# Output scaling, clipping, rounding and residual addition of the last stage on GpSimd instead of VectorE

## What was changed

The single buffer `y` becomes two. VectorE keeps only the pass that reads PSUM. The three scaling passes and the residual addition are issued on GpSimd, followed there by the store. The semaphore `y_read` tells that PSUM has been read, and `res_done` becomes two, one for each buffer.

```diff
-        y = sb("y", [128, GROUP, D])
+        y = two(sb, "y", [128, GROUP, D])
...
-                sp.wait_ge(res_done, atleast0(2 * i + b - 1))
+                sp.wait_ge(res_done[b], i)
                 sp.dma_start(h_again[b][:], src[2 * i + b]).then_inc(h_again_in[b], 16)
...
-            def store(i, b):
-                pool.wait_ge(res_done, 2 * i + b + 1)
-                pool.dma_start(dst[2 * i + b], res[b][:]).then_inc(stored[b], 16)
+            def output(i, b):
+                g = 2 * i + b
+                pool.wait_ge(y_read, g + 1)
+                pool.sem_inc(pool_fence)
+                nc.gpsimd.tensor_scalar(y[b][:], y[b][:], inv_out[:], 127.0, ALU.mult, ALU.min).then_inc(y_step, 1)
+                pool.wait_ge(y_step, 3 * g + 1)
+                pool.sem_inc(pool_fence)
+                nc.gpsimd.tensor_scalar(y[b][:], y[b][:], -128.0, MAGIC, ALU.max, ALU.add).then_inc(y_step, 1)
+                pool.wait_ge(y_step, 3 * g + 2)
+                pool.sem_inc(pool_fence)
+                nc.gpsimd.tensor_scalar(y[b][:], y[b][:], -MAGIC, s_out[:], ALU.add, ALU.mult).then_inc(y_step, 1)
+                pool.wait_ge(y_step, 3 * g + 3)
+                pool.wait_ge(h_again_in[b], 16 * (i + 1))
+                pool.wait_ge(stored[b], 16 * i)
+                pool.sem_inc(pool_fence)
+                nc.gpsimd.tensor_tensor(res[b][:], y[b][:], h_again[b][:], ALU.add).then_inc(res_done[b], 1)
+                pool.wait_ge(res_done[b], i + 1)
+                pool.sem_inc(pool_fence)
+                pool.dma_start(dst[g], res[b][:]).then_inc(stored[b], 16)
...
-                    pe.wait_ge(y_step, atleast0(4 * g - 3))
+                    pe.wait_ge(y_read, g)
...
-            def output(g, b, i, k):
...
+            def read_output(i, b):
+                dve.wait_ge(y_done, 2 * i + b + 1)
+                dve.wait_ge(res_done[b], i)
+                for t in range(GROUP):
+                    last = nc.vector.scalar_tensor_tensor(out=y[b][:, t, :], in0=y_ps[t][:, 0:D], scalar=y_scale[:],
+                                                          in1=b2[:], op0=ALU.mult, op1=ALU.add)
+                last.then_inc(y_read, 1)
...
-                    if f < 5 and not early:
-                        output(g - 2, b, i - 1, f)
+                    if f == 0 and not early:
+                        read_output(i - 1, b)
```

More of the change, by code:

```diff
@@ L1622, in ffn @@
             "normed_done", "turned", "hi_done", "rest_done", "mid_done", "lo_done"))
-        y_done, y_step, res_done = sem("y_done"), sem("y_step"), sem("res_done")
+        y_done, y_read, y_step, res_done = sem("y_done"), sem("y_read"), sem("y_step"), two(sem, "res_done")
         hid_done, gelu_done, quant_step, int_done = (sem(n) for n in (
             "hid_done", "gelu_done", "quant_step", "int_done"))
-        fence = sem("fence")
+        fence, pool_fence = sem("fence"), sem("pool_fence")
         block = ctx.enter_context(nc.Block())
@@ L1675, in _ @@
         def _(pool):
-            def store(i, b):
-                pool.wait_ge(res_done, 2 * i + b + 1)
-                pool.dma_start(dst[2 * i + b], res[b][:]).then_inc(stored[b], 16)
-            in_pairs(pool, STEPS, store)
+            def output(i, b):
[17 more added lines that the diff above has]
+                pool.dma_start(dst[g], res[b][:]).then_inc(stored[b], 16)
+            in_pairs(pool, STEPS, output)
             for b in range(2):
@@ L1865, in _ @@
             for b in range(2):
-                for k in range(5):
-                    output(STEPS - 2 + b, b, PAIR - 1, k)
+                read_output(PAIR - 1, b)
 def clear_semaphores(nc, numbers):
```

## The program it belongs to

```python
def _fq(x, scale, qmin, qmax):
    q = jnp.clip(jnp.round(x / scale), qmin, qmax) * scale
    return x + jax.lax.stop_gradient(q - x)

# x: layer-normed h, (64, 228, 192); W1 (768, 192), W2 (192, 768)
h1 = jnp.einsum('bsd,hd->bsh', x, _quant_weight(W1)) + b1
h1 = jax.nn.gelu(h1, approximate=False)
h1 = _fq(h1, s_gelu, -128.0, 127.0)
y = jnp.einsum('bsh,dh->bsd', h1, _quant_weight(W2)) + b2
y = _fq(y, s_out, -128.0, 127.0)
out = h + y
```

## Where the time went without the edit

| | us |
|---|---|
| median of three runs | 3022.05 |
| profiled execution | 3028.5 |
| its span | 3025.2 |
| PE busy | 2561.4 (85%) |
| DVE busy | 2329.0 (77%) |
| ACT busy | 1892.2 (63%) |
| POOL busy | 1203.4 (40%) |

### Its profile

How to read it: one execution, slowest core, us unless ns; L and a number is a source line. 1 busy time by engine, 2 the same in 40 slices (tenths; PEclk the granted TensorE clock), 3 DMA queues, 4 the chain that set the end, 5 groups by cost and what they waited for, 6 DMA issues and landing times. The chain is left out here.

```text
span 3025.2 us, 85961 instructions
## 1 busy us (share of the span) xinstructions
PE 2561.4 (85%) x28296; PEld 1475.3 (49%) x28296; DVE 2329.0 (77%) x4519; ACT 1892.2 (63%) x3844; POOL 1203.4 (40%) x2128
## 2 busy tenths in 40 slices
PE   7888888759999102999999999999999996877776
PEld 3444434336666001555555555555555553544454
DVE  7999999946666694777777777777777775888887
ACT  5656655513333001778888888888888873777776
POOL 0000000025555602767776777777677660000000
PEclk9888899879999555999999999999999997888898
DMA  2222222125544303777777777776777761122221
GB/s 71 63 64 64 66 64 62 59 81 138 138 137 133 87 0 88 165 170 171 176 175 170 170 179 170 171 180 171 170 177 174 170 163 41 59 70 71 80 75 63
DMA packets 323265, 355.14 MB, mean 117 GB/s; under 512 B 177610, under 2 KB 254507, under 8 KB 322956
## 3 DMA queue, kind: packets, MB, share of 16 engines
q0 software_dynamic: 138208, 181.82, 26.2%
q1 hardware_dynamic: 156252, 160.09, 18.5%
q10 hardware_dynamic: 28752, 12.56, 1.5%
HBM read 114.95 MB, written 70.39 MB: 61 GB/s over the span
## 5 line engine op out<-in xcount | busy, mean ns | idle before, releaser
L1251 POOL DMA_DIRECT2D d_by_query<-d_by_head x1536 | 888.2, 586 | 360.5 <-PE d_mix_ps L1312 297.4
L1492 DVE TENSOR_REDUCE d_low<-d_mix_ps 128x2 f32<-128x456 f32 x768 | 450.6, 627 | 340.4 <-PE d_mix_ps L1312 339.9
L1439 ACT ACTIVATE d_prob<-d_mix_ps,d_low 128x228 f32<-128x228 f32 x1536 | 565.8, 451 | 141.8 <-DVE d_low L1492 130.6
L1502 DVE COPY d_prob_t<-d_turn_ps 128x480 f32<-128x480 f32 x768 | 465.1, 647 | 2.2 <-PE d_turn_ps L1326 2.1
L1312 PE MATMUL d_mix_ps<-d_by_query,d_mix_w 64*64 64x456 f32 x3072 | 410.2, 570 | 9.3 <-DMA d_by_query<-d_by_head 7.1
L1431 ACT ACTIVATE d_by_head<-d_dots_ps 120x1368 f32<-120x1368 f32 x256 | 335.7, 1311 | 107.5 <-PE d_dots_ps L1297 107.2
L1703 PE MATMUL e_hid_ps<-e_part,e_w1q 96*128 96x384 bf16 x1368 | 291.4, 360 | 79.6 <-DVE e_part L1820 79.6
L1326 PEld LDWEIGHTS d_turn_ps<-d_ident,d_prob 60*128 60x128 f32 x6144 | 221.1, 138 | 279.0 <-issue 279.0
L1297 PE MATMUL d_dots_ps<-d_k_on,d_q_on 16*120 16x228 f32 x3072 | 272.8, 383 | 9.0 <-issue 5.8
L1326 PE MATMUL d_turn_ps<-d_ident,d_prob 60*128 60x60 f32 x6144 | 272.6, 229 | 2.0 <-issue 1.2
L650 POOL DMA_DIRECT2D s_gram<-b_gram x384 | 197.2, 514 | 177.2 <-DVE b_gram L796 130.3
(11 more groups left out here) (176 smaller groups left out, 4314.1 us busy)
## 6 DMA issues: line engine op xcount, KB each, us to landing
d_by_query<-d_by_head POOLq DMA_DIRECT2D x1536, 106.9 KB, 4.6
s_qk_t<-b_qk_t SPq DMA_DIRECT2D x64, 342.0 KB, 2.8
d_qk_t<-s_qk_t SPq DMA_DIRECT2D x64, 342.0 KB, 3.2
a_window<-windows SPq DMA_DIRECT2D x49, 306.0 KB, 2.8
a_patch_t<-patches_t SPq DMA_DIRECT2D x49, 256.0 KB, 2.9
e_h<-s_h SPq DMA_DIRECT2D x38, 288.0 KB, 3.5
e_h_again<-s_h SPq DMA_DIRECT2D x38, 288.0 KB, 2.9
out<-e_res POOLq DMA_DIRECT2D x38, 288.0 KB, 3.2
```

The lines of the kernel that those rows point to most:

```text
L1251: pool.dma_start(by_query[b][to:to + HG * (SUB - 1) + 1:HG], by_head[k][SLOTS * SUB * s:SLOTS * SUB * (s + 1), slot, :]).then_inc(relayed[ ...
L1439: last = nc.scalar.activation(prob[q % 2][s][:, c, 0:N], mix_ps[s][:, N * c:N * c + N], ACT.Exp, scale=-1.0, bias=low[q % 2][:, s, c:c + 1])
L1492: nc.vector.tensor_reduce(low[q % 2][:, s, :], mix_ps[s][:, 0:2 * N].rearrange("p (c n) -> p c n", c=2), AX_X, ALU.min).then_inc(lows_done, 1)
L1502: nc.vector.tensor_copy(prob_t[b][:, :, :, at:at + 4 * SUB], view(turn_ps[u][:], [4 * SUB * H, 2], [4 * SUB, H], [1, 4 * SUB]))\
```

## On the chip

Run time went up by 0.88%.

The changed kernel took 3056.36 us (median of four, 3048.80 to 3058.23), against 3022.61 us for the kernel before beside it. The ratio is 1.0088, 95% interval 1.0055 to 1.0121: slower by 0.9%, outside the range that was given. The medians themselves differ by 33.8 us, which is 1.1%; the ratios in this document are those on record, each with its interval, and not quotients of the two medians beside them.

A forecast was written before the change was run, and what follows sets the result against it. VectorE's in-order queue, plus latency between engines, was taken to bound the last stage. Of 2.19 us a step removed (83 us over 38 steps), 0.7 would stay, 27 us, giving 2995 us, range 2950 to 3035.

The forecast's parts named there:

- VectorE's queue sets the pace: Last stage: VectorE, busiest at 84.7 us of 100, paces each step of about 12.2 us, with latency between engines added.
- The whole 83 us: Last stage: ceiling of the gain, the 2.19 us a step taken from VectorE over 38 steps.
- 0.7 us a step would stay: Last stage: after half to two thirds of 2.19 us is lost to GpSimd hold-ups or ScalarE waits, a 27 us gain.
- GpSimd's price: GpSimd, last stage: 0.6 to 0.8 us per scaling pass, 1.2 to 1.8 for the addition, about 4 to 5 a step.
- The end: Kernel's end: the work moved to GpSimd adds 2 us once.
- The other side: Last stage: GpSimd passes hold VectorE up nearly their whole length, about 3.5 us a step; 3040 us; slower given 0.23.
- net loss of 0.5 us a step: Last stage, slower case: 3.5 us hold-up against 2.19 removed, a third taken up by idle time; gives 3040 us.

## Afterwards

### Why the prediction was wrong

The change was forecast to save 27 us and cost 0.9% (3056.36 against 3022.61 us, ratio 1.0088 with a 95% interval of 1.0055 to 1.0121). In the profiles the last stage grew by 22.3 us, from 481.8 to 504.1: 7.5 us in 17 pairs of steps (24.38 to 24.82 us each), 4.8 us in what follows them up to the last read of PSUM, and 10.2 us from there to the end.

**The main cause.** While they overlap, GpSimd's passes and VectorE's hold each other up, so VectorE's relief came back as longer passes. The two VectorE passes on each hidden block, untouched by the change, went from 412 and 351 ns to 525 and 526, 1.8 us a step against 2.19 us removed. With GpSimd's four passes left out and VectorE's queue as in the change, these passes took 413 and 349 ns, a pair of steps 21.36 us instead of 24.82, and the kernel 1.65% less than before. With the four passes run on tiles of their own beside the unchanged kernel, no computation depending on them, a pair took 25.94 us instead of 24.38 and the kernel became 1.0% slower. Both tests point the same way.

**That VectorE's queue sets the pace: right.** Taking 2.19 us a step from it, with no passes put on GpSimd, shortened a pair of steps from 24.38 to 21.36 us, 1.5 us a step. Up to 0.25 us of that can be due to earlier loads, since moving only the reload of the residual to GpSimd's queue took the old kernel's pair to 23.87 us. The whole 83 us, named as the ceiling, were not to be had: without passes on GpSimd the last stage became 57 us shorter (481.8 to 425.0 us).

**That 0.7 us a step would stay: wrong, and this is the step that failed.** The forecast let hold-ups and waits take half to two thirds of the 2.19 us. They took all of it and 0.2 us a step more. In time, the relief was worth up to 1.51 us a step and the passes on GpSimd, late loads included, cost 1.73. (Measured against the two kernels in which GpSimd's queue issues the reload, so that no load waits behind it, at 23.87 and 24.06 us a pair, the two are 1.26 and 1.35.) VectorE's own lengthening, 1.82 us, makes 1.26 us of that if it is counted at the rate of the relief (1.51 for 2.19), which is an estimate. Another 0.38 us is lateness: SyncE loads the next pair only after the residual addition, and with those loads no longer behind it the changed kernel's pair took 0.76 us less. (In the old kernel the same move gave 0.51, so this wait was there before, and about a third of it is new; in the kernel without passes on GpSimd, a delay of 5.8 us cost nothing.) The last tenth of a microsecond is not pinned down.

**GpSimd's price: under-estimated.** 0.6 to 0.8 us were allowed for each scaling pass, from a copy of 384 elements in 0.516 us. With VectorE idle, the pass with add and mult took 0.74 us, but the two with min or max took 2.20 and 2.14; the addition took 1.40, inside its range. The estimate scaled by element count and did not look at the operation. The queue did still fit: with waits between its passes and the store's issue it was taken for about 9.8 us in a step of 12.4, where 4 to 5 had been forecast. With min and max replaced by mult and add, the kernel came to 0.9986 of the old time (0.9964 to 1.0009) instead of 1.0088. So the price of these two passes decides between a loss and no change. What is left between no change and the gain of 1.65% is the sharing, with the late loads and an end that is still 5 us longer (15.0 against 10.0); these were not taken apart.

**The end: 2 us forecast, 10.2 measured.** The 2 us were named, but the sum that gave 2995 us left them out. From the last read of PSUM to the end it took 20.2 us instead of 10.0. The outputs of the last two steps go through GpSimd one after the other, each about 8.5 us with its store's issue, where VectorE's four passes had taken 2.4 us.

**The other side: its mechanism was named, at 3040 us.** It said that each GpSimd pass may hold VectorE up for nearly its length, with 0.23 for slower. Its sizes were off both ways. It took 3.5 us of hold-up a step, and VectorE's passes grew by 1.82, though GpSimd's lasted 7.68. Its net loss of 0.5 us a step does not follow from its terms (3.5 less a third, less 2.19, is 0.14); measured in the pairs were 0.22. That the last stage's loss (22.3 us) came near its 18 (3040 less 3022) is luck, as half of it arose at the end, which it did not count.

The forecast cited the Trainium skill, "SBUF — State Buffer", section "SBUF: two separate sides": VectorE and GpSimd share a port pair, which whichever starts first has for the whole instruction, where the VectorE instruction is in a two-port mode or has two SBUF inputs. No row shows the mode of the passes on the hidden blocks; that they are held up, the runs do. This case's traces agree in part. While GpSimd added two tiles (2783.38 to 2785.77 us), a VectorE pass of 0.41 us lasted until 2785.98. But inside a GpSimd pass with min from 2777.13 to 2779.58 us, a VectorE pass of normally 0.35 us began at 2777.53 and was through at 2778.31. There the measurement decides: such a pass did not hold VectorE up for all its length. The Trainium skill, "SBUF — State Buffer", section "Who interferes with whom", says that a VectorE instruction with at most one SBUF input, outside the two-port modes, is spared. The trace agrees with that in the pass that reads PSUM (408 ns before, 406 after) and in the statistics (345 and 344).

### What to carry to other kernels

Before moving elementwise passes from VectorE to GpSimd, ask what VectorE's remaining passes read at the same time. Here the passes from SBUF to SBUF on the hidden blocks grew; the pass that reads PSUM and the statistics did not. The busy time that leaves VectorE's queue can reappear in the mean duration of its untouched instructions, so compare those means first, and the engine's count against its busy time in one window. Price each GpSimd pass by its own operation, undisturbed. And look at the end of the kernel, where a slow engine's last outputs run one after the other with nothing beside them.

### What the runs showed of the hardware

- On GpSimd, `tensor_scalar` of 128x576 f32 took 0.74 us with add and mult and 2.20 or 2.14 us with min or max as one of its two operations, VectorE being idle. With min and max replaced, the same two passes took 0.73 and 0.67 us.
- The delay goes both ways. Beside VectorE's work GpSimd's passes took 2.44, 2.27, 1.04 and 1.94 us on average, where alone they took 2.20, 2.14, 0.74 and 1.40.
- With no passes on GpSimd, a window of the last stage had the full granted clock (1.00, 2.4 GHz), against 0.88 in the same window of the kernel before, and a hidden-layer matmul took 330 ns instead of 359. TensorE's waits for the split had fallen from 2.05 to 1.33 us a step (75.8 and 49.2 us, 37 each). What of the shorter pair is due to the clock I did not separate. (Over 2600 to 2950 us the clock was 0.98 to 1.00 without the passes; the changed kernel had anything from 0.88 to 0.97.)
